# Experts and combine in one block, with outputs kept in SBUF and all of x2 loaded over the weight ring

## The edit

`experts` and `combine` become one function with one block. The outputs of each expert go from `o` directly into `outs`, by four transfers inside SBUF, each from the 8 partitions of one k into one partition. "Picked" is read once, for all batches, into `pk`; the products use 32 of its partitions for each batch in place of a zero-padded tile of 128. x2 of all 32 batches is loaded over the 16 slots of the ring, two batches to a slot, each slot once its last weights have been used. The results go to eight PSUM banks that were the experts', in the order group, half of the tokens, batch in the group.

```diff
+        self.xr = sh.over("xr", 0, [P, B, TT, D])
+        self.pk = st.enter_context(nc.sbuf_tensor("pk", [P, NG, T], F32))
...
+    def load_x(self, sp, out, slot, done):
+
+        sp.dma_start(self.xr[:, 2 * slot:2 * slot + 2, :, :].rearrange("p b t n -> p (b t) n"),
+                     out[2 * slot:2 * slot + 2].rearrange("b (t p) n -> p (b t) n", p=P)).then_inc(done, 16)
...
+        Y = HP + TPh + OP + FP
...
+        def place(b, t):
+
+            return 8 * (b // GB) + GB * t + b % GB
...
+            sp.dma_start(pk[:], picked_dram.rearrange("g p t -> p g t")).then_inc(jt.p_in, 16)
+
             for n in range(2):
-                sp.wait_ge(stored[n], 16 * (NP - 1))
-            for k in range(GB):
-                sp.dma_start(jt.outs[E * k:E * k + E - 2, :, :],
-                             outs_dram[0:E - 2, NG * k:NG * k + NG, :]).then_inc(jt.outs_in, 16)
...
+                sp.wait_ge(h_mm, E - 1 + n)
+                for slot in range(PER * n, PER * n + KC):
+                    jt.load_x(sp, out, slot, piece_in[slot])
+                sp.wait_ge(o_mm, E - 1 + n)
+                for slot in range(PER * n + KC, PER * n + PER):
+                    jt.load_x(sp, out, slot, piece_in[slot])
...
-            def store(e, n):
-                after(pool, f_out, e + 1)
-                pool.dma_start(outs_dram[e], o[:, n, :]).then_inc(stored[n], 16)
...
+            for e in range(E):
+                pool.wait_ge(f_out, e + 1)
+                for k in range(GB):
+                    pool.dma_start(outs[E * k + e:E * k + e + 1, :, :],
+                                   o[NG * k:NG * k + NG, e % 2, :]).then_inc(stored[e % 2], 16)
...
-                after(act, stored[n], i * 16)
+                after(act, stored[n], i * 16 * GB)
...
+            for b in range(B):
+                act.wait_ge(y_sum, place(b, TT - 1) + 1)
+                act.dma_start(out[b].rearrange("(t p) n -> p t n", p=P), xr[:, b, :, :]).then_inc(x_out, 16)
+            act.wait_ge(x_out, 16 * B)
...
+            dve.wait_ge(gated, 1)
+            for g in range(NG):
+                for t in range(TT):
+                    for k in range(GB):
+                        b = g * GB + k
+                        if t == 0 and k % 2 == 0:
+                            dve.wait_ge(piece_in[b // 2], 16 * (NP + 1))
+                        dve.wait_ge(y_mm, place(b, t) + 1)
+                        nc.vector.scalar_tensor_tensor(xr[:, b, t, :], Y[place(b, t) % 8][:, :], gate[:, 1:2],
+                                                       xr[:, b, t, :], ALU.mult, ALU.add).then_inc(y_sum, 1)
...
+            pe.wait_ge(jt.p_in, 16)
+            for n in range(2):
+                pe.wait_ge(stored[n], 16 * GB * NP)
+            for g in range(NG):
+                for t in range(TT):
+                    for k in range(GB):
+                        after(pe, y_sum, place(g * GB + k, t) + 1 - 8)
+                        mm(Y[place(g * GB + k, t) % 8][:, :], pk[E * k:E * k + E, g, P * t:P * t + P],
+                           outs[E * k:E * k + E, g, :], start=True, stop=True).then_inc(y_mm, 1)
```

More of the change, by code:

```diff
@@ L117, in __init__ @@
         self.outs = st.enter_context(nc.sbuf_tensor("outs", [P, NG, D], F32))
-        self.xr = sh.over("xr", 0, [P, 2, GB, TT, D])
-        self.pz = sh.over("pz", 2 * GB * TT * D, [P, 2, GB, T])
+        self.xr = sh.over("xr", 0, [P, B, TT, D])
+        self.pk = st.enter_context(nc.sbuf_tensor("pk", [P, NG, T], F32))
         self.gate = st.enter_context(nc.sbuf_tensor("gate_f", [P, 2], F32))
[L121 to L135, removed]
+        self.p_in = sem("p_in_f")
+        self.g_in = sem("g_in_f")
+    def load_x(self, sp, out, slot, done):
+        sp.dma_start(self.xr[:, 2 * slot:2 * slot + 2, :, :].rearrange("p b t n -> p (b t) n"),
+                     out[2 * slot:2 * slot + 2].rearrange("b (t p) n -> p (b t) n", p=P)).then_inc(done, 16)
 def attention_and_routing(nc, sh, w1, w2, x, ctx, g_xattn, wq, bq, wk, bk, wv, bv, wo, bo, gate_w, gate_b, out,
@@ L901, in _, with experts_and_combine @@
             run_batches(pe, step)
-def experts(nc, sh, jt, w1, w2, g_ffn, out, picked_dram, outs_dram):
+def experts_and_combine(nc, sh, jt, w1, w2, g_ffn, out, picked_dram):
     st = ExitStack()
@@ L929, in experts @@
         stored = [sem("stored0"), sem("stored1")]
+        gated, y_mm, y_sum, x_out = (sem(n) for n in ("gated", "y_mm", "y_sum", "x_out_f"))
+        Y = HP + TPh + OP + FP
+        xr, pk, outs, gate = jt.xr, jt.pk, jt.outs, jt.gate
         block = st.enter_context(nc.Block())
         NP = E // 2
+        def place(b, t):
+            return 8 * (b // GB) + GB * t + b % GB
         @block.sync
@@ L944, in _ @@
                 sh.load_piece(sp, w1, w2, 1, 1, i - PER)
+            sp.dma_start(gate[:, 0:1], g_ffn.rearrange("(a n) -> a n", a=1).broadcast_to([P, 1])).then_inc(jt.g_in, 16)
             with sp.Fori(1, NP) as i:
@@ L947, in _ @@
                 expert(i * 2 + 1, 1)
-            sp.dma_start(jt.gate[:, 0:1], g_ffn.rearrange("(a n) -> a n", a=1).broadcast_to([P, 1])).then_inc(jt.g_in, 16)
+            sp.dma_start(pk[:], picked_dram.rearrange("g p t -> p g t")).then_inc(jt.p_in, 16)
             for n in range(2):
-                sp.wait_ge(stored[n], 16 * (NP - 1))
-            for k in range(GB):
-                sp.dma_start(jt.outs[E * k:E * k + E - 2, :, :],
-                             outs_dram[0:E - 2, NG * k:NG * k + NG, :]).then_inc(jt.outs_in, 16)
[L955 to L967, removed]
+                sp.wait_ge(h_mm, E - 1 + n)
[4 more added lines that the diff above has]
+                    jt.load_x(sp, out, slot, piece_in[slot])
         @block.gpsimd
         def _(pool):
-            def store(e, n):
-                after(pool, f_out, e + 1)
-                pool.dma_start(outs_dram[e], o[:, n, :]).then_inc(stored[n], 16)
[L974 to L979, removed]
+            for e in range(E):
[3 more added lines that the diff above has]
+                                   o[NG * k:NG * k + NG, e % 2, :]).then_inc(stored[e % 2], 16)
         @block.scalar
@@ L987, in expert @@
                 after(act, f_mm, e + 1)
-                after(act, stored[n], i * 16)
+                after(act, stored[n], i * 16 * GB)
                 nc.scalar.activation(o[:, n, :], FP[n][0:B, :], ACT.Copy).then_inc(f_out, 1)
+            act.wait_ge(jt.g_in, 16)
+            act.activation(gate[:, 1:2], gate[:, 0:1], ACT.Tanh).then_inc(gated, 1)
             expert(0, 0, 0)
@@ L1056, in _ @@
                 expert(i * 2 + 1, 1, i)
[L1059 to L1128, removed]
@@ L1133, in build @@
     picked_dram = nc.dram_tensor("picked_scratch", [NG, P, T], F32, kind="Internal").ap()
-    outs_dram = nc.dram_tensor("outs_scratch", [E - 2, B, D], F32, kind="Internal").ap()
     with ExitStack() as st:
@@ L1140, in build @@
         jt = Joint(nc, st, sh)
-        experts(nc, sh, jt, A["L0_ffn_w1"], A["L0_ffn_w2"], A["g_ffn"], out, picked_dram, outs_dram)
-        combine(nc, jt, out, picked_dram)
+        experts_and_combine(nc, sh, jt, A["L0_ffn_w1"], A["L0_ffn_w2"], A["g_ffn"], out, picked_dram)
 def kernel(**inputs):
```

## What the kernel has to compute

```python
# x2 = x + tanh(g_xattn) * attention(...)        x2: (32, 256, 512)
vals, idx = top_k(softmax over tokens of the gate's logits, 8)   # 8 tokens for each batch and expert
merged = einsum('bked,bke->bed', tok, vals)      # one weighted token for each batch and expert
h = gelu(concat([merged, 1]) @ w1[e])            # w1: (32, 513, 2048)
o = concat([h, 1]) @ w2[e]                       # w2: (32, 2049, 512), o: (batch, expert, 512)
out = x2 + tanh(g_ffn) * (o scattered back to its 8 tokens, times vals)
```

## Baseline

| what | us |
|---|---|
| median of 3 runs | 2255.39 |
| lowest and highest run | 2252.31, 2255.76 |
| the profiled execution, span | 2251.1 |
| TensorE busy | 1960.7 |
| VectorE busy | 1243.8 |
| ScalarE busy | 971.1 |

### One profiled run, no edit

How to read it: one execution, slowest core, us unless ns; L and a number is a source line. 1 busy time by engine, 2 the same in 40 slices (tenths; PEclk the granted TensorE clock), 3 DMA queues, 4 the chain that set the end, 5 groups by cost and what they waited for, 6 DMA issues and landing times. The chain is left out here.

```text
span 2251.1 us, 41843 instructions
## 1 busy us (share of the span) xinstructions
PE 1960.7 (87%) x13886; PEld 1347.7 (60%) x13886; DVE 1243.8 (55%) x2501; ACT 971.1 (43%) x3127; POOL 160.1 (7%) x196
## 2 busy tenths in 40 slices
PE   5999999999999999999999999977766776767676
PEld 4888878888888888788877888742111111111122
DVE  5778777877787778777877887651000000000134
ACT  3666666666566666665666666641000000000000
POOL 1001010010010001001101001000000000000000
PEclk8999999999999999999999999988888788888889
DMA  5565656565556456556556556769999999999979
GB/s 162 140 151 148 144 132 155 138 156 123 149 150 152 122 143 156 142 125 146 153 136 152 123 144 146 205 235 380 422 422 422 422 423 422 422 423 422 401 253 385
DMA packets 138012, 520.34 MB, mean 231 GB/s; under 512 B 26333, under 2 KB 27357, under 8 KB 104894
## 3 DMA queue, kind: packets, MB, share of 16 engines
q1 hardware_dynamic: 117270, 460.82, 63.4%
q0 software_dynamic: 11840, 40.25, 5.5%
q10 hardware_dynamic: 8704, 16.78, 1.9%
HBM read 344.99 MB, written 38.40 MB: 170 GB/s over the span
## 5 line engine op out<-in xcount | busy, mean ns | idle before, releaser
L469 ACT ACTIVATE pr<-S,negmax 128x256 f32<-128x256 f32 x1024 | 476.7, 472 | 505.5 <-DVE negmax L645 441.5
L645 DVE TENSOR_REDUCE negmax<-S 128x2 f32<-128x512 f32 x512 | 350.7, 685 | 200.2 <-PE S L777 199.2
L787 PE MATMUL TP<-ident,pr 128*128 128x128 f32 x2048 | 307.4, 273 | 0.2
L787 PEld LDWEIGHTS TP<-ident,pr 128*128 128x128 f32 x2048 | 236.6, 140 | 1.5 <-issue 1.5
L1043 PE MATMUL OP<-ring,hT 128*32 128x512 f32 x1024 | 169.8, 823 | 74.2 <-DMA ring<-L_ffn_w_in 70.1
L738 PE MATMUL A<-xT,w_q 128*128 128x256 f32 x1536 | 218.6, 292 | 6.6 <-issue 5.1
L777 PE MATMUL S<-k_stack,q_stack 128*128 128x256 f32 x1024 | 210.7, 287 | 10.0 <-issue 5.5
L1026 PE MATMUL HP<-ring,m 128*32 128x512 f32 x1024 | 160.5, 777 | 66.6 <-DMA w2b<-L_ffn_w_in 65.3
L738 PE MATMUL A<-cT,w_k 128*128 128x256 f32 x1536 | 215.8, 290 | 2.8 <-DVE cT L598 2.8
L747 PE MATMUL A<-w_o,oT 128*128 128x512 f32 x768 | 209.5, 408 | 0.6 <-DVE oT L636 0.6
L747 PE MATMUL A<-w_v,cT 128*128 128x512 f32 x768 | 209.0, 408 | 0.0
(11 more groups left out here) (115 smaller groups left out, 2234.0 us busy)
## 6 DMA issues: line engine op xcount, KB each, us to landing
ring<-L_ffn_w_in SPq DMA_DIRECT2D x256, 1024.0 KB, 25.9
q_stack<-qk SPq DMA_DIRECT2D x512, 128.0 KB, 2.4
k_stack<-qk SPq DMA_DIRECT2D x512, 128.0 KB, 2.3
xt<-x_in SPq DMA_DIRECT2D x32, 512.0 KB, 3.6
ct<-ctx_in SPq DMA_DIRECT2D x32, 512.0 KB, 3.8
x<-x_in POOLq DMA_DIRECT2D x32, 512.0 KB, 5.2
y_out<-x POOLq DMA_DIRECT2D x32, 512.0 KB, 3.2
xr<-y_out SPq DMA_DIRECT2D x32, 512.0 KB, 12.4
```

The costliest lines, as they stand in the source:

```text
L469: last = nc.scalar.activation(pr[:, s % 2, q, :], S[s % 2][:, T * q:T * q + T], ACT.Exp, bias=negmax[:, s % 2, q:q + 1], accum_out=den[:, ...
L645: nc.vector.reduce_max(negmax[:, s % 2, :], S[s % 2][:, :].rearrange("p (q t) -> p q t", q=TT), axis=AX.X, negate=True).then_inc(maxed, 1)
L787: last = turn(TP[hh % 2][:, T * kt + P * qt:T * kt + P * qt + P], pr[:, hh % 2, qt, P * kt:P * kt + P], ident[:])
```

## A guess before measuring

The prediction took DMA transfers to bound the kernel: 18 us (hole) + 3.4 us (slower stretch before it) + 4.7 us (read back) = 26 us saved, about 2 us given back for compute, hence 2230 us, range 2219 to 2247 us.

## On the chip

The kernel now needs 0.57% more time.

The changed kernel takes 2267.42 us (median of 4 runs, 2266.2 to 2270.79), the kernel before 2255.35 us beside it. The ratio is 1.0057, with a 95% interval from 1.0043 to 1.0072: the change makes the kernel 12 us slower.

A forecast was written before the change was run, and what follows sets the result against it.

The forecast's parts named there:

- carry the same bytes as before: While the experts run: the new output stores, four transfers per expert in place of one, move unchanged bytes; no cost counted.
- The hole: Seam from experts to combine, 2140 to 2170 us: DMA engines not full; queued x2 loads fill it, saving 18 us.
- the seam: Passage from the experts to the combine, where transfers ran at 200, 116 and 187 GB/s between 2140 and 2170 us.
- The read back: Reading the experts' outputs back from HBM, 4 x 480 KB = 2.0 MB; dropping it saves 4.7 us at 422 GB/s.
- The compute as a limit: Kernel's end: VectorE needs 48 us, ending near 2208 us; transfers, near 2220 us, narrowly stay the limit; 2 us given back.
- The other side: Experts: uneven small stores or long-held o buffers add over 1 us each, ending near 2265 us; chance of slower 0.05.

## Afterwards

### Why the prediction was wrong

I had forecast 2230 us, from 2219 to 2247, and the kernel took 2267.4 us.

**The main cause: the stores inside SBUF slow the weights' transfers.** I had written that the new stores "carry the same bytes as before" and so cost nothing. That is the step that failed. An expert took 21.24 us in place of 20.42, which over 30 experts is about 25 us; the profiled executions show 23.5 us between the first expert and the last output. With the outputs stored to HBM and read back again and all else of the change kept, the expert took 20.42 us and the kernel 2255.3 us. What counts is where the bytes land. Four stores onto one partition each, onto 8 neighbours each and onto 8 partitions four apart each cost 21.24, 21.13 and 20.78 us for an expert; one store onto 32 neighbours and one onto 32 partitions four apart cost 20.69 and 20.44 us. With one partition all packets of a store are written at one spot, and the weights' packets, 313 ns long on average before, take about 432 on average and up to 1098 ns beside them. The DMA's busy share hides this, as it stays near 1 while the rate falls from 422 to 407 GB/s.

The Trainium skill has the rule for it, on the page "SBUF — State Buffer", section "Door 1: The DMA port swizzle": transfers reach SBUF through 16 ports, four neighbouring partitions share one, and partitions four apart use different ones, up to 32 apart, where the port is the same again. By that rule a store of the five kinds above reaches, in their order, 1, 2, 8, 8 and 16 ports, and the runs agree: within each number of stores, more ports meant a shorter period. The page "DMA: Bandwidth & Descriptors", section "Back-pressure in remote DMA", says that a saturated port of the destination stalls the engines that write to it, and their other queues too; it speaks of transfers between cores, and the packets of up to 1098 ns here would fit it within one core. That the wait is at the ports was not measured directly; that the distance of the partitions sets it is shown.

**The hole was to be filled: only in part.** I had counted 18 us for the stretch at the seam in which the engines were not full, and 3.4 us ahead of it. The changed kernel has a hole of 11.4 us of its own. Its cause in the kernel before was missed too: I had put the end of the weights near 2136 us, but one engine was late, its last packet of weights started at 2150.8 us, and after that the rate was still that of about one engine (32 GB/s). In the changed kernel the load of x2 that follows was begun at 2155 us and took 21 us to issue. Without the two small bias loads of each expert the hole fell to 2.3 us and the kernel to 2257.6 us, all of it by the shorter period of the experts (20.84 us); the time from the last output to the end stayed at 79 us. So most of the hole was not room to be filled at a gain: it was the lead of 15 engines over the late one, about 0.4 us for each expert as an estimate. What reads in that stretch would give was not tried, nor was the kernel before without its bias loads. Each bias row goes as one packet, so on one engine. The Trainium skill's page "DMA: Bandwidth & Descriptors", section "Why a DMA increments its semaphore by 16 and not by 1", says that a transfer on the hardware queues takes the lowest-numbered engines, as many as it uses. By that rule every bias row falls to the same engine, and the run without them agrees.

**The read back: right in kind, too small.** I had 4.7 us, by bytes at 422 GB/s. With it the tail from the last output is 88.4 to 88.7 us in the new block, without it 77 to 79: about 10 us. Its 120 packets of 16 KB took 1.20 us each, which spread over 16 engines is 9.0 us, and the engines moved 211 to 214 GB/s while fully busy. Each of its transfers writes to 30 neighbouring partitions, which by the findings above is the likely reason; no run changed that alone. It makes up nearly all of the 11.3 us by which the tail became shorter; the merged block and the loads over the ring account for about 2 us.

**The compute as a limit: right.** I had said that the transfers stay the limit. VectorE finishes at 2247.6 us, where I had 2208, as the last output is copied at 2187.2 us and not near 2157; and the DMA engines move 407 GB/s before and after that, to the end at 2266.5.

**The other side:** the way to a slower kernel that I had named, small stores into single partitions that add over 1 us to each expert and end near 2265 us, is close to what came, at 0.82 us for an expert. Its mechanisms were not: I had blamed an uneven split over the engines or a long hold of the output's buffer. Four stores to HBM, in the same 32 packets of 2 KB, cost 0.16 us, so the split is worth that at most. The buffer was not held long: a store landed 5.6 us after its issue in place of 5.0, and ScalarE's copy into the buffer waited for TensorE alone in all 32 experts. That the forecast of 2265 us for this way was so near is therefore luck. I gave all slower outcomes a chance of 0.05, which was too little for a change of every store in a stage bound by transfers.

With one store for each expert onto partitions four apart, the tail of the change and the old period together gave 2242.1 us in one run, about 15 us less than the kernel before. That is what the rest of the change is worth, as far as one run tells; its layout is not one that the products can use as they stand.

### What to carry to other kernels

When transfers bound a stage, cost a small store inside SBUF by how far apart the partitions lie that it writes to, not by its bytes: 64 KB beside a stream of 8.4 MB cost 0.8 us in four stores onto one partition each, and 0.02 us in one store onto 32 partitions spread over all 128. A DMA share near 1 with a lower rate is the sign of it. Before counting on a gap between two streams of loads being filled, look whether the gap is one late engine (a rate near a sixteenth): the others are only ahead, and what makes the one late has to go first. Look too how long the first issue behind it takes.

### What the runs showed of the hardware

- Four stores of 16 KB onto single partitions of SBUF stretch other transfers' 8 KB packets from 313 ns to as much as 1098 ns, for three to four microseconds after a store's start. Issued from ScalarE's queue they do the same (1012 ns).
- Transfers of 480 KB onto 30 neighbouring partitions ran at 211 and 214 GB/s with all engines busy (share 1.00 and 1.02), half of the 422 GB/s of transfers onto all 128. Their 16 KB packets took 1.20 us, the 8 KB packets of those 0.31.
- Two loads of 10 KB in all, each a single row, cost up to 0.4 us for an expert: as an estimate, 10 KB at a sixteenth of 422 GB/s is 0.39 us. The period follows the late engine (20.84 us without them, 21.24 with them), while the DMA share (1.02) and the rate (406 GB/s) are the same.
- The issue of one 1 MB load took 21 us on SyncE's queue while older transfers were pending, though 15 of the 16 engines were mostly idle for the last part of it.
